# The x tile one batch sooner, rows normalised two batches ahead, and a new deal of the side tiles in a one-block transformer kernel

## The edit

Steps and tiles: `plan` takes the batch's number. x leaves step 0 of batch `b` for the end of step 11, where it is the x tile of batch `b + 2`; the first front gets x of batch 1 at its end. `normalise` of batch `b + 2` comes at the end of step 3 on VectorE. All side tiles are dealt anew:

| step | before | after |
|---|---|---|
| 0 | c0, x | c0, q |
| 1 | c0, q, q | c0, q, q |
| 2 | c0, q | c0, v |
| 3 | r1, a, a, k | k, a, a |
| 4 | r1, r1, a | r1, v |
| 5 | r1, a, v, b | r1, a, a, b |
| 6 | b | r1, r1, b |
| 7 | c1, b, k | c1, b, k |
| 8 | c1, c1, v | c1, c1 |
| 9 | r0, o, r0 | r0, r0, v, v |
| 10 | o, k | o, r0, r0 |
| 11 | v, v, r0, r0 | o, k, x |

The banks follow the new order, in turns of four as before (`deal` in the place of `in_order`). Two further edits go with it. The keys' t0 is no longer a matmul: VectorE makes a column of it once (key_t0s, for both halves of the partitions, from two small loads), and in emptying a k tile it adds the column to key 0, high part first, and writes the low part of key 0 by itself; ScalarE and `high_low` take columns 1 to 255. The first v tile, instead of the first k tile, waits for the values' t0. SP's load of the feed-forward weights into wa_lo waits for the last k tile too.

```diff
 def plan(b):
...
+    def front(s, *tiles):
+        steps[s] += [(nb, kind, j) for kind, j in tiles for nb in [b + 2 if kind == "x" else b + 1] if nb < B]
...
+NORMALISE = 3
...
+        first_front = deal([[(0, kind, j) for kind, j in tl] for tl in FIRST_FRONT] + [[(1, "x", 0)]])
...
+                sp.dma_start(key_t0_sb[r, :], key_t0).then_inc(ld_t0, 16)
+            sp.dma_start(val_t0_sb[:], val_t0_in.rearrange("(o a) d -> o a d", o=1)).then_inc(ld_t0, 16)
...
             sp.wait_ge(filled["v"], TILES["v"] * B)
+            sp.wait_ge(filled["k"], TILES["k"] * B)
...
-                    copy(hi[:, pairs, :], whole, SCALE if kind == "q" else 1.0).then_inc(moved_hi[kind], 1)
+                    if kind == "q":
+                        copy(hi[:, pairs, :], whole, SCALE).then_inc(moved_hi["q"], 1)
+                    else:
+                        copy(hi[:, pairs, 1:S], whole[:, :, 1:S]).then_inc(moved_hi["k"], 1)
...
-                    ins = high_low(eng, lo[:, pairs, :], whole, hi[:, pairs, :])
+                    eng.tensor_scalar(hi[:, pairs, 0], whole[:, :, 0], key_t0s[:, 0:1], None, ALU.add).then_inc(t0_added, 1)
+                    high_low(eng, lo[:, pairs, 1:S], whole[:, :, 1:S], hi[:, pairs, 1:S])
+                    eng.wait_ge(t0_added, b.at(TILES["k"], j + 1))
+                    ins = eng.scalar_tensor_tensor(out=lo[:, pairs, 0], in0=whole[:, :, 0], scalar=key_t0s[:, 0:1],
+                                                   in1=hi[:, pairs, 0].bitcast(F32), op0=ALU.add, op1=ALU.subtract)
...
-                    if s == 0 and b.exists(1) and b.exists(-1):
-                        normalise(b.after(1), filled["x"], hn_ready)
...
+                    if s == NORMALISE and b.exists(2):
+                        normalise(b.after(2), filled["x"], hn_ready)
...
-                        if kind == "k":
-                            pe_.wait_ge(t0_ready, 3)
...
-                        more = [(G[:, r * S:r * S + 2], key_t0[:], at_0[:, 0:2])] if kind == "k" else ()
-                        ins = project(G[:, r * S:r * S + S], False, slice(0, S), w_qkv, slice(n0, n0 + 128), more)
+                        ins = project(G[:, r * S:r * S + S], False, slice(0, S), w_qkv, slice(n0, n0 + 128))
...
                     if static_first(b) and j == 0:
                         pe_.wait_ge(raw_lo, 6)
+                        pe_.wait_ge(t0_ready, 3)
```

More of the change, by code:

```diff
@@ L41, with plan, own, tail @@
 CHUNK = H * DH
-def plan(with_tail, with_front):
+def plan(b):
     steps = [[] for _ in range(H)]
[L49 to L52, removed]
+    def own(s, *tiles):
+        steps[s] += [(b, kind, j) for kind, j in tiles]
+    def tail(s, *tiles):
+        if b > 0:
+            steps[s] += [(b - 1, kind, j) for kind, j in tiles]
+    def front(s, *tiles):
+        steps[s] += [(nb, kind, j) for kind, j in tiles for nb in [b + 2 if kind == "x" else b + 1] if nb < B]
     tail(0, ("c0", 0))
-    front(0, ("x", 0))
+    front(0, ("q", 0))
     tail(1, ("c0", 1))
-    front(1, ("q", 0), ("q", 1))
+    front(1, ("q", 1), ("q", 2))
     tail(2, ("c0", 2))
[L58 to L64, removed]
+    front(2, ("v", 0))
+    front(3, ("k", 0), ("a", 0), ("a", 1))
+    tail(4, ("r1", 0))
+    front(4, ("v", 1))
+    tail(5, ("r1", 1))
+    front(5, ("a", 2), ("a", 3), ("b", 0))
+    tail(6, ("r1", 2), ("r1", 3))
     front(6, ("b", 1))
@@ L68, in plan @@
     tail(8, ("c1", 1), ("c1", 2))
[L69 to L76, removed]
+    own(9, ("r0", 0), ("r0", 1))
+    front(9, ("v", 2), ("v", 3))
+    tail(10, ("o", 0))
+    own(10, ("r0", 2), ("r0", 3))
+    tail(11, ("o", 1))
+    front(11, ("k", 2), ("x", 0))
     return steps
@@ L84 @@
                [("a", 2), ("a", 3)], [("b", 0), ("b", 1)], [("b", 2)], [("v", 0), ("v", 1)], [("v", 2), ("v", 3)]]
[L85 to L89, removed]
+LAST_TAIL = [[(kind, j) for kind in kinds for j in range(TILES[kind])] for kinds in (("c0",), ("r1", "c1"), ("o",))]
 FRONT_DMAS = 12
@@ L209, in build @@
         in_low = sb("in_low", [128, 1])
-        key_t0 = sb("key_t0", [128, 128], F32R)
+        key_t0_sb = sb("key_t0_sb", [128, 2])
+        key_t0s = sb("key_t0s", [128, 1])
         val_t0 = sb("val_t0", [128, HALF * DH], F32R)
@@ L236, in build @@
             pe_sb = sb_early("pe_sb", [128, TC, D])
[L237 to L238 removed]
+            val_t0_sb = sb_early("val_t0_sb", [1, 2, DH])
+            val_t0s = sb_early("val_t0s", [1, DH])
         raw = [raw_sb[:, c * CHUNK:c * CHUNK + CHUNK] for c in range(6)]
@@ L312, in build @@
         t0_high = sem("t0_high")
+        t0_added = sem("t0_added")
         front_dma = sem("front_dma")
@@ L339, in build, with deal @@
         o_sent = [sem(f"o_sent{p}") for p in range(2)]
-        def in_order(b, steps, first, before):
-            seq = list(before)
-            out_steps = []
+        dealt = []
+        def deal(steps):
+            with_banks = []
             for tl in steps:
[L347 to L360, removed]
-        def tiles(b):
[L364 to L371, removed]
+                with_banks.append([])
+                for k, kind, j in tl:
+                    n = len(dealt)
+                    with_banks[-1].append((Batch(k), kind, j, n % G_BANKS, dealt[n - G_BANKS] if n >= G_BANKS else None))
+                    dealt.append((Batch(k), kind, j))
+            return with_banks
+        first_front = deal([[(0, kind, j) for kind, j in tl] for tl in FIRST_FRONT] + [[(1, "x", 0)]])
+        batch_tiles = [deal(plan(k)) for k in range(B)]
+        last_c0, last_rel, last_out = deal([[(B - 1, kind, j) for kind, j in tl] for tl in LAST_TAIL])
+        def tiles(b):
+            return batch_tiles[b.k]
         EMB_BANKS = 8 - G_BANKS
@@ L375, in build @@
         embeddings_behind = {0: (2, 3), 1: (4, 5), 2: (6, 7)}
[L376 to L382, removed]
         def x_bank(b):
@@ L778, in _ @@
             dve.memset(ones[:], 1.0).then_inc(low_set, 1)
-            for t in (key_t0, val_t0, at_0):
+            for t in (val_t0, at_0):
                 dve.memset(t[:].bitcast(F32), 0.0).then_inc(t0_cleared, 1)
@@ L949, in _ @@
             behind(last, H + 2, WEIGH, move_wt)
-            for tl in last_c0:
-                side(tl)
+            side(last_c0)
             norm_block(Batch(1))
-            for tl in last_rel:
-                side(tl)
+            side(last_rel)
             low_x(Batch(1))
-            for tl in last_out:
-                side(tl)
+            side(last_out)
             aggregate(3)
```

27 lines of the change are left out of this document (13 added, 14 removed).

## What the kernel has to compute

```python
h = emb * sqrt(192) + pe                              # (8, 256, 192)
x = layernorm(h)
q, k, v = split(x @ qkv_w.T)                          # 12 heads of 64
attn = (q @ k.T + einsum("bhqd,qkd->bhqk", q, r_p_k)) * 64 ** -0.5
attn = softmax(attn)
out = attn @ v + einsum("bhqk,qkd->bhqd", attn, r_p_v)
h = h + out @ proj_w.T + proj_b
h = h + gelu(layernorm(h) @ in_weight.T + in_bias) @ out_weight
```

## Baseline

| | us |
|---|---|
| median of 3 runs | 578.39 |
| lowest and highest | 576.25, 582.48 |
| profiled execution | 578.48 |
| its span, first to last instruction | 576.7 |
| TensorE busy in the span | 515.5 (89%) |
| VectorE busy | 373.9 (65%) |
| ScalarE busy | 340.7 (59%) |
| GpSimd busy | 185.0 (32%) |

### Profiler output for the unedited kernel

The page is one execution under the profiler, slowest core; times in us unless marked ns, Lnnn a source line. Parts: engine busy times, 40 slices in busy tenths (PEclk is TensorE's granted clock), DMA queues, the critical chain, the costliest instruction groups (busy, mean ns, idle before and its releaser), DMA issues.

```text
span 576.7 us, 11915 instructions
## 1 busy us (share of the span) xinstructions
PE 515.5 (89%) x4496; PEld 490.4 (85%) x4496; DVE 373.9 (65%) x910; ACT 340.7 (59%) x926; POOL 185.0 (32%) x177
## 2 busy tenths in 40 slices
PE   4795998799989998999899989998999878889997
PEld 3794998699979997999789978997899768779996
DVE  5854447776777677767776776687668888752220
ACT  4354577477647764776467646764676676634331
POOL 4804424512451245123512351236123563100000
PEclk9889799799979997999799979997999899889999
DMA  8624021003000300030003000200021200000001
GB/s 219 102 29 123 2 35 22 2 2 50 7 2 2 50 8 2 2 48 8 2 2 44 13 2 1 43 15 1 1 37 21 96 2 1 1 1 28 24 19 41
DMA packets 14002, 15.98 MB, mean 28 GB/s; under 512 B 7421, under 2 KB 11716, under 8 KB 13732
## 3 DMA queue, kind: packets, MB, share of 16 engines
q1 hardware_dynamic: 13802, 15.17, 13.7%
q10 hardware_dynamic: 144, 0.07, 0.0%
HBM read 7.36 MB, written 2.36 MB: 17 GB/s over the span
## 4 chain that ended last, share of the span: by engine, by line
PE 64%; DVE 13%; ACT 10%; issue 6%; SPq 4%; POOL 2%; DMA 1%; DVEq 0%; POOLq 0%
PE bank L1002 20%; PE bank L1057 9%; PE bank L1021 7%; PE bank L1031 6%; PE bank L1130 6%; PE bank L1189 5%; ACT P L677 5%; DVE OT L643 4%; PE bank L1051 3%; PE bank L1044 2%; PE bank L1046 2%; PE bank L1045 2%; DVE hn L814 2%; SPq L420 2%; DVE negmax L839 1%
## 5 line engine op out<-in xcount | busy, mean ns | idle before, releaser
L524 POOL TENSOR_TENSOR P<-P,rden 128x512 f32<-128x512 f32 x96 | 98.9, 1042 | 272.6 <-DVE rden L844 272.5
L686 ACT ACTIVATE PT_hi<-bank 128x512 fp32r<-128x512 f32 x96 | 57.3, 597 | 79.5 <-PE bank L1031 79.1
L677 ACT ACTIVATE P<-bank,negmax 128x256 f32<-128x256 f32 x192 | 89.1, 471 | 20.4 <-DVE negmax L839 19.2
L643 DVE TENSOR_TENSOR OT<-bank,OT 64x225 f32<-64x225 f32 (+2 forms) x224 | 84.6, 378 | 5.0 <-PE bank L1051 0.4
L1031 PE MATMUL bank<-ident,P 128*128 128x128 f32 x384 | 65.0, 295 | 17.7 <-DVE PT_lo L175 15.2
L175 DVE TENSOR_TENSOR PT_lo<-bank,PT_hi 128x512 fp32r<-128x512 f32 x96 | 65.5, 682 | 20.9 <-ACT PT_hi L686 19.8
L839 DVE TENSOR_REDUCE negmax<-bank 128x2 f32<-128x512 f32 x96 | 61.6, 683 | 13.6 <-PE bank L1021 13.1
L1002 PE MATMUL bank<-x_hi,wa_hi 128*128 128x256 f32 x192 | 60.4, 325 | 8.7 <-DVE x_lo L175 5.3
L1031 PEld LDWEIGHTS bank<-ident,P 128*128 128x128 f32 x384 | 44.4, 148 | 27.7 <-issue 16.4
L1057 PE MATMUL bank<-q_hi,key_hi 128*34 128x90 f32 (+3 forms) x272 | 60.9, 249 | 5.3 <-DVE q_lo L600 5.3
L1044 PE MATMUL bank<-PT_hi,V_hi 128*128 128x256 f32 x192 | 64.1, 334 | 1.0 <-DVE WT L175 0.5
(11 more groups left out here) (112 smaller groups left out, 1284.2 us busy)
## 6 DMA issues: line engine op xcount, KB each, us to landing
rel_whole<-rel_stage SPq DMA_DIRECT2D x32, 96.0 KB, 3.5
rel_whole<-rel_stage SPq DMA_DIRECT2D x32, 90.0 KB, 2.9
out<-OT SPq DMA_DIRECT2D x8, 192.0 KB, 2.0
raw_sb<-in_qkw SPq DMA_DIRECT2D x3, 384.0 KB, 7.9
raw_sb<-in_qkw SPq DMA_DIRECT2D x6, 192.0 KB, 7.9
val_raw<-in_val_rel SPq DMA_DIRECT2D x3, 264.0 KB, 5.8
pw_sb<-in_proj_w SPq DMA_DIRECT2D x1, 576.0 KB, 4.5
rel_whole<-in_w SPq DMA_DIRECT2D x1, 576.0 KB, 4.2
```

Source lines behind the costliest of these rows:

```text
L524: pool.tensor_tensor(P[h % 3][:], P[h % 3][:], rden[:, h % 4, :].unsqueeze(2).to_broadcast([128, TC, S]), ALU.mult).then_inc(probs_scaled, 1)
L643: ins = eng.tensor_tensor(dst, src, dst, ALU.add)
L677: ins = act.activation(P[h % 3][:, t, :], score_bank[h % 2][:, t * S:t * S + S], ACT.Exp, bias=negmax[:, h % 4, t:t + 1], accum_out=den[:, ...
```

## On the chip

The kernel now needs 8.1% less time.

The changed kernel takes 532.41 us (median of 4 runs, 530.95 to 532.60), beside 577.97 for the kernel before (4 runs): a ratio of 0.9195, 95% interval 0.914 to 0.925. The forecast was 537.5 and the range 529 to 557. The profiled execution took 532.53, with a span of 530.7.

The account below looks back on a forecast made before the run. Apart from stops and a lowered clock, TensorE's own issue bounds the kernel. Six batches each save 7.9 less 1.5 us, 38.4, plus 2.5 at the edges: 578.4 - 40.9 = 537.5 us, range 529 to 557.

Parts of the forecast that it names:

- The four waits: TensorE's stops in steps 0 to 3, at x tile, step 1's transposition, q and first a tile; 4.1 us a batch goes.
- the cover that the prediction reckoned for even steps: An even step needs 1.55 us of side tiles on TensorE to cover the chain of VectorE and ScalarE.
- The clock stays up: Without stops of that size TensorE's clock stays at its upper level in each batch, saving 2.8 us a batch.
- the first rival: The clock still falls in each batch, after many short stops: 16.8 us back, 554 us; chance 0.09.
- the a tile's stop of 1.07: TensorE's wait for the last q_lo at the first a tile, said to be followed by no clock fall.
- The k matmuls: Each of three k tiles loses two small matmuls, 0.34 us each, 1.0 us a batch saved.
- New waits: TensorE's new waits from step 8, step 4, step 0, step 2 and the seams: 1.5 us a batch, between 0 and 4.1.
- the 0.2 for seams: A share of 0.2 us a batch for the seams within the 1.5 us of new TensorE waits.
- Normalising in step 3 costs nothing: Step 3's slack hides normalising on VectorE; held by POOL's scaling it would cost at most 2 x 0.72 us a batch, 546.
- Edges: Outside batches 1 to 6: batch 0 1.8 us less, the front 0.7, last batch and feed-forward 0; 2.5 in all.
- the moved waits: VectorE's backlog at k2 and x returns to TensorE, 4.1 us a batch instead of 1.5, without a fall: 553; chance 0.09.
- the falling clock: The clock still falls in each batch, 2.8 us back in each of six, 554 us; chance 0.09.

Follow-up runs that it names:

- e7: Changed kernel with the old deal of all other side tiles, keeping x sooner, normalising in step 3 and the column; 554.64 us.
- e11: Changed kernel with the last q tile back in step 2 and the first v tile at the end of step 3, behind a tiles and k; 548.57 us.
- e1: Changed kernel with the keys' t0 again as two small matmuls in each k tile; 535.85 us.
- e8: Changed kernel without the two operations on key 0's column, which leaves t0 out of the keys; 530.01 us.
- e2: Kernel before with only the keys' t0 as a column that VectorE adds; 576.44 us.
- e9: Changed kernel with the third k tile ahead of the output tile in step 11; 531.89 us.
- e5: Changed kernel with one v tile moved from step 9 to step 8; 531.90 us.
- e10: Changed kernel with third k ahead of step 11's output tile, second r1 in step 4, third v in step 5, fourth v in step 8; 532.51 us.
- e3: Kernel before with rows normalised in step 3, two batches ahead; x still in step 0, old deal, t0 by matmul; 565.04 us.
- e4: Changed kernel with normalising, still two batches ahead, put back ahead of the maxima of step 0; 547.08 us.
- e12: Changed kernel with the third v tile moved from step 9 to 8 and the third k tile ahead of step 11's output tile; 529.49 us.
- e6: Changed kernel with the last q tile in step 2, the first v tile in step 1, and a tiles ahead of k in step 3; 563.09 us.

## Afterwards

### Why the prediction was right, and where its steps were off

- **The four waits go, 4.1 a batch.** Right, but for 0.11 ahead of step 1's transposition. They didn't go by the early x and normalising alone: e7, which has both in the old deal, keeps 1.36 at the transposition and 0.97 at the a tile. The q tile in step 0, which is the cover that the prediction reckoned for even steps, removes the first; that q ends a step earlier removes the second, as e11 shows by putting it back.
- **The clock stays up, 2.8 a batch.** Right in its result: 1.00 in all six batches. The argument against the first rival was too good. It took the a tile's stop of 1.07, followed by no fall, as evidence that one stop of that size is harmless; e11 has one of 1.4 (1.22 idle) and a fall in half of the batches. The changed kernel has no stop over 0.7, and in batches 1 to 6 no run had a fall behind stops of that size alone.
- **The k matmuls, 1.0 a batch.** Too much. The step took a k tile (1.57) against a q tile (1.23), but the k tile was followed by scores and the q tile by a transposition; with the same successor a k tile is 0.2 shorter (e1), 0.6 a batch. And the column that takes their place costs 0.37 (e8), so that the swap gave 0.25 in the new deal, and nothing in the old (e2).
- **New waits, 1.5 a batch.** By starts 1.4: 0.67 in step 9 (0.61 forecast), 0.37 around step 1's transposition (0.11 ahead of it, 0.26 behind; 0.2 for step 0), 0.24 in step 3 (up to 0.3 for step 2), 0.11 in step 5 (0.17 for step 4); the 0.2 for seams can't be told from the rest. Each shows one step behind the place where its lateness arises. e8 and e9 confirm where step 0's comes from, and e9 takes it away (0.39). e5 confirms that step 8 lacks a tile, and that VectorE, not the tile alone, sets steps 8 to 11; in e10 it is GpSimd's scaling, which waits for VectorE's reciprocals.
- **Normalising in step 3 costs nothing.** Right: batch 6 of after has neither normalising nor an x tile, and its scores of steps 2, 4, 6 and 8 follow each other as in batch 4 to 0.02 us (8.47, 8.41 and 8.61, beside 8.45, 8.40 and 8.61); it is shorter only in steps 10 and 11, by the x tile (9.18 for 9.62). The hold by GpSimd's scaling that the prediction priced at 546 didn't come: in step 3 of after (batch 4) the first piece starts 0.11 before the scaling ends, and two pieces take 0.67.

```profile
265.74 2.04 POOL L508 TENSOR_TENSOR P<-P,rden 128x512 f32<-128x512 f32 x2 [4.92 <-DVE rden L835]
...
267.67 0.67 DVE L805 TENSOR_SCALAR hn<-h_sb,mv,rstd 128x192 f32<-128x192 f32 x2
```

- **Edges, 2.5.** In all 5.2, with each term off: 2.7 in front (0.7), 0.6 in batch 0 (1.8), 1.9 in the last part (0). In front, the kernels with the t0 matmul took 53.3 (before), 53.4 (e1) and 51.9 (e3), those with the column 50.3 to 52.0; so part of the 2.7 is one execution's luck. In the last part much of the 1.9 goes with the clock: it was at 0.50 there for 10.2 us in before and for 6.9 in after. The other kernels with after's deal or a near one fall in two groups: e1, e4, e10, e11 and e12, with 7 to 8 us at 0.50, took 125.4 to 126.5; e5, e6, e8 and e9, with 10 to 14, took 127.7 to 127.9. The old deal, with 10 to 11, took 128.2 (before), 129.8 (e7) and 129.9 (e2). So the deal gives something there, and how much of the 1.9 is one execution's luck stays open.
- **The sum.** The loop gave 40.8 for 38.4, the edges 5.2 for 2.5: 5.1 us below the forecast. In batch 4, 4.1 + 2.8 + 0.6 - 1.4 makes 6.1 of the 6.6 us measured (58.0 to 51.4). Most of the rest is short delays of the old deal, which the prediction passed over ("From step 4 on the blocks stand that close"): step 7's transposition (309.88) took 0.54 to the weighing instead of 0.41, and in step 9 r0's five matmuls, which need 0.32, took 0.58 to the output tile. In after neither is left: step 7's transposition takes 0.38, and ten matmuls of r0 in step 9 take 0.66. The two rows of before:

```profile
320.17 0.48 PE L1051 MATMUL bank<-WT,val_sb 96*64 96x90 f32 x5
...
320.75 2.19 PE L1130 MATMUL bank<-pw_sb,OT 128*128 128x192 f32 x12
```

Of the rivals, the moved waits and the falling clock were real possibilities: e4 and e11, each one move away, have both. What stays open is which stop lowers the clock. The same two stops, to 0.02 us, did so in batch 5 of e3 and not in batch 3.

### What to carry to other kernels

Moving a producer ahead pays in full only if filler work then covers the chain at the place that it left (without it, e7 has half of the gain): for each step, compare the dependent engines' chain with the work that TensorE has in it, and check the next step's first consumer too. Put an instruction that nobody awaits soon behind the ones that somebody does; the same normalising cost 1.5 to 3 us a batch in step 0, where it also ran beside GpSimd, and nothing in step 3. When an engine without idle time lies one step behind, filling a gap of TensorE gives back only a part: here half (0.27 of 0.57).

### What the runs showed of the hardware

Normalising beside GpSimd is slower than alone. In e4 the two pieces of hn, from 152.32, take 1.98 us together, where the two in step 3 of after take 0.67. GpSimd's rows beside them:

```profile
151.77 1.04 POOL L485 TENSOR_TENSOR rel<-rel_whole,in_low 128x512 fp32r<-128x512 f32 x1
152.89 1.29 POOL L175 TENSOR_TENSOR rel<-rel_whole,rel 128x512 fp32r<-128x512 f32 x1
```

GpSimd's operations end at 152.81 and 154.18, the pieces of hn at 152.93 and 154.30: each ends 0.12 after the one beside it, though one took 0.61 and the other 1.45. The Trainium skill (SBUF — State Buffer, "Who interferes with whom") calls the port pair that the two engines share an exclusive lock; these rows agree with that. Not every operation of VectorE is held: x_lo, beside the first of the two, took its usual 0.42.

The kernel before has the same in each of batches 1 to 6; here is batch 4:

```profile
276.54 1.63 DVE L814 TENSOR_SCALAR hn<-h_sb,mv,rstd 128x192 f32<-128x192 f32 x2
276.99 1.06 POOL L501 TENSOR_TENSOR rel<-rel_whole,in_low 128x512 fp32r<-128x512 f32 x1
```

The second piece ends at 278.17, 0.12 after GpSimd's operation (278.05), and the two take 1.63 instead of 0.67. So some 0.96 of the 1.17 that the x tile waited for hn goes with GpSimd's operations beside it. No run has normalising in step 0 without them, so this share is read from rows and not shown by an experiment.

The clock fell for stops that it had let pass a batch before (e3, e11), and stayed at 1.00 through e7's two stops, of 1.15 to 1.20 and 0.79 to 0.90 idle, in all six batches: size alone doesn't tell.
